# Batch 0's scores ahead of batch 1's products, own rows from the features, a later load of the weights

## The chip, the cores and the metric

One Trainium2 chip, all eight NeuronCores, one launch. Each core computes the output of 128 of the 1024 nodes in all 8 batches, and no core speaks to another. The time is that of the slowest core, in device microseconds. A core has five engines with queues of their own: TensorE (PE), VectorE (DVE), ScalarE (ACT), GpSimd (POOL) and SyncE (SP), which here only issues the transfers. They wait for one another on semaphores, and a waiting instruction holds everything behind it on its engine.

## What is computed

The reference is a graph attention layer and a mixture of eight experts, each with a residual:

```
xn  = layernorm(x);  h = xn @ W.T
e   = leaky_relu((h @ a_left)[:, :, None] + (h @ a_right)[:, None, :], 0.2)
e   = where(adj == 0, -1e9, e)
x   = x + softmax(e) @ h
xn2 = layernorm(x);  w = softmax(mean over batches(xn2) @ Wr + br)      # per node
for each of 8 experts:
    t = relu(bn(xn2 @ W1 + b1, g1, be1, m1, v1))
    t = relu(bn(t @ W2 + b2, g2, be2, m2, v2))
    y = t @ Wo + bo
out = x + sum over experts(y * w)
```

with x of 8 x 1024 x 128 and adj of 8 x 1024 x 1024 integers. `bn` is `g * (h - m) * rsqrt(v + 0.001) + b`.

## The kernel before

**Data.** A core reads all the features of a batch (`x_t`, 128 partitions by 8 tiles of 128, in pairs of tiles, 512 KB), its own 128 rows of the adjacency (`adj_t`, 512 KB) and all weights (`w_raw`, 1536 KB, loaded once). The tiles are rolled so that a core's own rows are tile 0. A second copy of the own rows of all batches (`own`, 512 KB) serves the residual alone. `x_t` has 4 slots, `adj_t` 3.

**The attention, per batch b.** DVE takes the statistics of x (`batch_stats`, 4 instructions) and eight dot products of the raw rows with the right attention vector (`node_sums`, into `r_raw`), and one with the left one (`own_sum`, into `l_raw`). POOL makes 1/sigma by a power (`rstd`, into `n_rstd`), multiplies it into `r_kept` (`node_scores`) and `l_col` (`own_score`), and scales x to `xs` (`scaled`). For batches 0 and 1 the two small products are made by DVE instead. PE spreads `r_kept` over the rows and adds the mask (`row_scores`, lines 815 and 821), ACT makes the positive part (`rising`, `slope_part`, line 440), DVE combines both and takes the row's extreme (`scores`, line 618), ACT takes exponentials (line 449), PE transposes them (835), ACT copies them (424), PE multiplies with `xs` (`attend`, 848) and projects (`project`, 856). DVE adds the own rows (`residual`, line 630, giving `x1`).

**The order.** The order on each engine is written out by hand. The row scores of batch b+1 wait for the scores of batch b (they share two PSUM banks), for `r_kept(b+1)` and for the mask. Stage s on DVE holds the scores of batch s, the statistics and dots of batch s+2, and the residual of batch s-1: three dots stand ahead of it, five behind. PE runs `output_shifts` in stages 3, 4 and 5, between the transposes and the attention; it is the first to read the weights.

**The transfers.** SP issues them in a fixed order on one queue. x(b) waits until slot b-4 has been read (`r_raw`, `xs`), adj(b) until `mask(b-3)` is made. `own` goes between adj(2) and x(3), the weights behind x(3).

**The experts.** Layer 1 is computed in three products, from weights and tokens that are split in a high and a low part. ACT makes the high part of the weights, POOL the low one (`weights_lo`, line 370), behind `scaled(7)`. Scale and shift of both layers' `bn` (`bn_s`, `bn_t`) are made by POOL at the start, around `rstd(0)`. From layer 1's first product on PE is busy nearly without a break.

Of the kernel before, what the change touches and what calls it, by code (L numbers as in the profile page):

```python
# [8 lines left out]
P = 128  # L9
# [5 lines left out]
ALU = mybir.AluOpType  # L15
# [8 lines left out]
MASKED = 2.0 ** 100  # L24

ADJ_SLOTS = 3
X_SLOTS = 4
XS_SLOTS = 3
G_SLOTS = 3
A1_SLOTS = 4  # L30
EARLY = 6

def gat_moe(nc, x_pairs, x_own, adj, smalls, weights, out):

# [2 lines left out]
    T = N // P  # L39
# [8 lines left out]
    with ctx:  # L48
        def sb(name, shape, dt=F32):
            return ctx.enter_context(nc.sbuf_tensor(name, shape, dt))  # L50

        def sem(name):
            return ctx.enter_context(nc.semaphore(name))
# [37 lines left out]
        r_kept = sb("r_kept", [P, 2, T])  # L91


        own = sb("own", [P, B, D])
        l_raw = sb("l_raw", [P, B])
        l_col = sb("l_col", [P, 2])
        adj_t = sb("adj_t", [P, ADJ_SLOTS, N], I32)
# [49 lines left out]
        small_loaded = sem("small_loaded")  # L147
        x_loaded = [sem(f"x_loaded{i}") for i in range(X_SLOTS)]
        x_first_loaded = sem("x_first_loaded")
        own_loaded = sem("own_loaded")  # L150
        adj_loaded = [sem(f"adj_loaded{i}") for i in range(ADJ_SLOTS)]
        w_loaded = sem("w_loaded")
        stored = sem("stored")
# [123 lines left out]
        @block.sync  # L277
        def _(sp):
            def load_x(b):

                if b >= X_SLOTS:
                    sp.wait_ge(r_raw_ready, b - X_SLOTS + 1)
                    sp.wait_ge(xs_ready, b - X_SLOTS + 1)
                sp.dma_start(x_t[:, b % X_SLOTS], x_pairs[b].rearrange("p t d e -> p (t d e)")).then_inc(x_loaded[b % X_SLOTS], 16)

            def load_adj(b):

                if b >= ADJ_SLOTS:
# [12 lines left out]
            load_x(2)
            load_adj(2)
            sp.dma_start(own[:], x_own).then_inc(own_loaded, 16)
            load_x(3)
            sp.dma_start(w_raw[:].rearrange("p w n -> p (w n)"), weights.rearrange("p w e n -> p (w e n)")).then_inc(w_loaded, 16)
            load_adj(3)
            for b in range(4, B):
                load_x(b)
                load_adj(b)
            sp.wait_ge(y_ready, 1)  # L310
            sp.dma_start(out.rearrange("d b f -> d (b f)")[:, half(0)], y_out[:, half(0)]).then_inc(stored, 16)
            for i in range(2):
                sp.wait_ge(y_ready, i + 2)
                sp.dma_start(out.rearrange("d b f -> d (b f)")[:, half(1)][:, quarter(i)], y_out[:, half(1)][:, quarter(i)]).then_inc(stored, 16)
            sp.wait_ge(stored, 48)

        @block.gpsimd
        def _(pool):
# [13 lines left out]
            def rstd(b):  # L332
                variance(b)
                pool.wait_ge(n_var_ready, b + 1)

                if b >= 3:
                    pool.wait_ge(r_ready, b - 2)
                    pool.wait_ge(l_ready, b - 2)
                tt(n_rstd[:, b % 3], n_var[:, b % 2], minus_half[:, 0:T], ALU.pow).then_inc(n_rstd_ready, 1)  # L339

            def node_scores(b):

                pool.wait_ge(n_rstd_ready, b + 1)
                pool.wait_ge(r_raw_ready, b + 1)
                pool.wait_ge(rb_psum, b - 1)
                tt(r_kept[:, b % 2], r_raw[:, b % 2], n_rstd[:, b % 3], ALU.mult).then_inc(r_ready, 1)

            def own_score(b):

                pool.wait_ge(lw_ready, b + 1)  # L350
                pool.wait_ge(relu_ready, b - 1)
                tt(l_col[:, b % 2:b % 2 + 1], l_raw[:, b:b + 1], n_rstd[:, b % 3, 0:1], ALU.mult).then_inc(l_ready, 1)

            def scaled(b):
# [26 lines left out]
            pool.wait_ge(bn_step, 2)  # L381
            tt(bn_s[:, E:], bn_s[:, E:], pair[1][:, E:], ALU.mult).then_inc(s2_ready, 1)
            rstd(0)
            tt(bn_s[:, 0:E], bn_t[:, 0:E], minus_half[:, 0:E], ALU.pow).then_inc(bn_step, 1)
            pool.wait_ge(bn_step, 3)
            tt(bn_s[:, 0:E], bn_s[:, 0:E], pair[1][:, 0:E], ALU.mult).then_inc(bn_step, 1)
            tt(bn_t[:], pair[2], pair[3], ALU.subtract).then_inc(bn_step, 1)
            pool.wait_ge(bn_step, 5)
            pool.wait_ge(s2_ready, 1)
            tt(bn_t[:], bn_t[:], bn_s[:], ALU.mult).then_inc(bn_step, 1)  # L390
            pool.wait_ge(bn_step, 6)
            tt(bn_t[:], bn_t[:], pair[4], ALU.add).then_inc(bn_step, 1)
            pool.wait_ge(bn_step, 7)
            nc.gpsimd.tensor_scalar(neg_t2[:], bn_t[:, E:], -1.0, 1.0, ALU.mult, ALU.mult).then_inc(bn_step, 1)
            rstd(1)
            scaled(0)
            for b in range(2, B + 1):
                if b < B:
                    rstd(b)
                    node_scores(b)  # L400
                    own_score(b)
                scaled(b - 1)
                if b in (4, 6):
                    rstd2((b - 4) // 2)
            weights_lo(0)
            rstd2(2)
            weights_lo(1)
# [14 lines left out]
        def _(act):  # L422
# [84 lines left out]
            for s in range(B):  # L507
                exponentials(s)
                if s >= 1:
                    copy_attT(s - 1)  # L510
                if s == 6:
                    act.wait_ge(shift_T_psum, 3)
                    copy(shift_T[:], shift_T_ps).then_inc(shift_T_psum_read, 1)
                if s == B - 2:
                    weights_hi(0)
                if s + 1 < B:
                    rising(s + 1)
                else:

                    act.wait_ge(bn_step, 8)  # L520
                    relu1(0)
                copy_pT(s, 0)
                copy_pT(s, 1)
                if s + 2 < B:
                    non_edges(s + 2)
                if s == B - 2:
                    weights_hi(1)
                if s in (3, 5):
                    normalise((s - 3) // 2)
                if s in (4, 6):  # L530
                    tokens_hi((s - 4) // 2)
# [36 lines left out]
        def _(dve):  # L568
# [56 lines left out]
            def residual(b):  # L625
                dve.wait_ge(rcp_ready, b + 1)
                dve.wait_ge(att_psum, b + 1)
                if b == 0:
                    dve.wait_ge(own_loaded, 16)
                v.scalar_tensor_tensor(x1_of(b), att_ps, row_rcp[:, b % 2:b % 2 + 1], own[:, b], ALU.mult, ALU.add).then_inc(x1_ready, 1)  # L630

            def x1_statistics(q):

# [105 lines left out]
            node_sums(1, range(1))  # L739
            node_sums(1, range(1, T))  # L740
            own_sum(1)
            own_score(1)
            node_scores(1)
            scores(0)
            batch_stats(2)
            node_sums(2, range(1))
# [2 lines left out]
            for s in range(1, B):  # L749

                scores(s)
                if s + 2 < B:
                    batch_stats(s + 2, range(1))
                row_reciprocal(s - 1)
                if s in (5, 7):
                    tokens_lo((s - 5) // 2)
                if s + 2 < B:
                    batch_stats(s + 2, range(1, TP))
                    node_sums(s + 2, range(1))
                    node_sums(s + 2, range(1, 3))  # L760
                    own_sum(s + 2)
                if s == B - 1:
                    normalise(2)
                residual(s - 1)
                if s == B - 1:
                    weights_scaled()
                if s + 2 < B:
                    node_sums(s + 2, range(3, T))
                if s in (2, 4, 6):
                    x1_statistics(s // 2 - 1)  # L770
                if s in (2, 4, 6):
                    x1_variance(s // 2 - 1)
                if s in (3, 5):
                    x1_offset((s - 3) // 2)
# [30 lines left out]
        def _(pe):  # L805
# [270 lines left out]
```

## Time and profile before

| | us |
|---|---|
| median of 3 runs (106.47 to 107.12) | 106.51 |
| the profiled execution | 106.91 |
| its span, slowest core (5 and 6) | 105.1 |
| span of core 0 | 104.4 |
| span of the fastest core (4) | 103.5 |

| engine | busy, us | share of the span |
|---|---|---|
| PE | 91.0 | 87% |
| DVE | 72.9 | 69% |
| ACT | 61.4 | 58% |
| POOL | 50.6 | 48% |

The profile is of core 6. A share is an average over stages that have different limits: in the first 19 us PE waits, from about 57 us on it hardly does. So the chain of waits and the instructions in order of time say more than these shares. A start time and a duration stand first in each of their rows; brackets behind an instruction hold how long its engine stood idle before it, and what ended that.

### The profile page before, as it was taken

The numbers are of one execution on the slowest core, as the hardware profiler recorded it, in microseconds if no ns is written. First come the engines' busy times: TensorE is split into PE (matmuls) and PEld (weight loads), VectorE is DVE, ScalarE is ACT, GpSimd is POOL, SyncE is SP. The second block draws the span as 40 slices with busy tenths as digits, with TensorE's granted clock in tenths as the row PEclk, the third lists the DMA queues.
The fourth block names the chain that finished last, engine by engine and source line by source line (L and its number), as shares of the span: only waits on it lengthen the run. The fifth ranks groups of instructions, "written<-read, shape, count | busy, mean of one in ns | idle before, by whom it ended". The sixth has DMA issues, their size and how long they took to land.

```text
span 105.1 us, 1738 instructions; the slowest of 8 cores (103.5 to 105.1 us)
## 1 busy us (share of the span) xinstructions
PE 91.0 (87%) x509; PEld 71.6 (68%) x509; DVE 72.9 (69%) x283; ACT 61.4 (58%) x102; POOL 50.6 (48%) x67
## 2 busy tenths in 40 slices
PE   3539680799988899999997999999999999999990
PEld 3439570779787889798876896767555475767660
DVE  0078939969498999799918853252648777789870
ACT  4005570469697899979999856889720242322200
POOL 4079997295587888867999870750000000000000
PEclk9999999557999999999999999999999999999999
DMA  0998999989853828000000000000000000002002
GB/s 30 212 269 257 357 302 362 329 287 356 278 207 50 352 55 351 6 3 0 0 0 0 6 0 0 0 0 0 0 0 0 0 6 0 0 0 103 0 0 100
DMA packets 3321, 11.24 MB, mean 107 GB/s; under 512 B 368, under 2 KB 752, under 8 KB 3184
## 3 DMA queue, kind: packets, MB, share of 16 engines
q1 hardware_dynamic: 3312, 11.13, 33.0%
q8 instruction: 4, 0.07, 0.2%
q14 instruction: 5, 0.04, 0.2%
HBM read 10.61 MB, written 0.52 MB: 106 GB/s over the span
## 4 chain that ended last, share of the span: by engine, by line
PE 69%; POOL 9%; issue 6%; ACT 5%; DMA 4%; DVE 3%; SPq 0%; DVEq 0%; ACTq 0%; POOLq 0%
PE bank L848 14%; PE bank L914 12%; PE bank L815 6%; PE bank L835 5%; PE bank L921 5%; DMA small<-smalls 4%; PE bank L898 4%; PE bank L900 4%; PE bank L899 4%; POOL n_rstd L339 3%; PE bank L821 3%; ACT probsT L424 2%; PE bank L928 2%; PE bank L925 2%; PE bank L926 2%
## 5 line engine op out<-in xcount | busy, mean ns | idle before, releaser
L480 ACT ACTIVATE a<-bank,bn_t,bn_s 128x512 f32<-128x512 f32 x16 | 12.4, 778 | 16.6 <-PE bank L900 16.6
L848 PE MATMUL bank<-probsT,xs 128*128 128x128 f32 x128 | 16.8, 286 | 2.0 <-ACT probsT L424 1.9
L848 PEld LDWEIGHTS bank<-probsT,xs 128*128 128x128 f32 x128 | 15.7, 199 | 3.1 <-issue 3.0
L914 PE MATMUL bank<-a,w_raw 128*128 128x512 f32 x30 | 15.4, 595 | 0.0
L578 DVE BATCH_NORM_STATS2 n_stats<-x_t 128x6 f32<-128x256 f32 x32 | 11.6, 412 | 5.4 <-DMA x_t<-x_pairs 5.4
L359 POOL TENSOR_TENSOR xs<-x_t,n_rstd 128x1024 f32<-128x1024 f32 x8 | 15.2, 1901 | 0.2 <-issue 0.2
L584 DVE CUSTOM_DVE_ANT_0 y_out<-x_t,wr_b 128x128 f32<-128x128 f32 x64 | 14.6, 285 | 0.5 <-ACT wr_b L498 0.5
L339 POOL TENSOR_TENSOR n_rstd<-n_var,minus_half 128x8 f32<-128x8 f32 x8 | 14.0, 1750 | 0.7
L815 PE MATMUL bank<-ident,r_kept 128*128 128x128 f32 x64 | 9.3, 293 | 3.7 <-DVE neg_max L618 3.6
L440 ACT ACTIVATE slope_part<-bank,l_col 128x1024 f32<-128x1024 f32 x8 | 8.9, 1117 | 4.7 <-PE bank L821 4.7
L449 ACT ACTIVATE probs<-score,neg_max 128x1024 f32<-128x1024 f32 x8 | 9.2, 1151 | 4.0 <-DVE neg_max L618 4.0
L815 PEld LDWEIGHTS bank<-ident,r_kept 128*128 128x128 f32 x64 | 7.9, 150 | 4.1 <-issue 4.0
L898 PE MATMUL bank<-xT_hi,w_hi 128*128 128x512 f32 x16 | 10.5, 657 | 0.0
L618 DVE CUSTOM_DVE_ANT_0 score<-bank,slope_part 128x1024 f32<-128x1024 f32 x8 | 9.7, 1216 | 0.9 <-ACT slope_part L440 0.9
L431 ACT ACTIVATE mask<-adj_t,big 128x1024 bf16<-128x1024 int32 x8 | 9.2, 1151 | 1.2 <-DMA adj_t<-adj 1.2
L835 PE MATMUL bank<-ident,probs 128*128 128x128 f32 x64 | 9.2, 291 | 0.0
L424 ACT ACTIVATE probsT<-bank 128x512 f32<-128x512 f32 x16 | 8.8, 597 | 0.1
L680 DVE SCALAR_TENSOR_TENSOR a_g<-bank,neg_t,route_b 128x512 f32<-128x512 f32 x9 | 6.8, 750 | 2.6 <-PE bank L914 1.9
L835 PEld LDWEIGHTS bank<-ident,probs 128*128 128x128 f32 x64 | 8.1, 152 | 0.5 <-issue 0.5
L630 DVE SCALAR_TENSOR_TENSOR x<-bank,row_rcp,own 128x128 f32<-128x128 f32 x8 | 2.8, 350 | 7.2 <-PE bank L856 5.7
L680 DVE SCALAR_TENSOR_TENSOR a_g<-a,neg_t,route_b 128x512 f32<-128x512 f32 x6 | 4.3, 750 | 4.9 <-PE bank L921 2.6
L826 PE MATMUL bank<-ident 128*128 128x128 f32 x30 | 5.7, 358 | 1.6 <-POOL ident L324 1.6
(125 smaller groups left out, 171.1 us busy)
## 6 DMA issues: line engine op xcount, KB each, us to landing
adj_t<-adj SPq DMA_DIRECT2D x8, 512.0 KB, 9.7
x_t<-x_pairs SPq DMA_DIRECT2D x7, 512.0 KB, 6.3
w_raw<-weights SPq DMA_DIRECT2D x1, 1536.0 KB, 18.9
x_t<-x_pairs SPq DMA_DIRECT2D x2, 256.0 KB, 4.7
own<-x_own SPq DMA_DIRECT2D x1, 512.0 KB, 12.7
out_T<-y_out SPq DMA_DIRECT2D x1, 256.0 KB, 2.7
out_T<-y_out SPq DMA_DIRECT2D x2, 128.0 KB, 1.9
small<-smalls SPq DMA_DIRECT2D x1, 117.0 KB, 4.5
```

Of the source, the lines that this page charges most:

```text
L339: tt(n_rstd[:, b % 3], n_var[:, b % 2], minus_half[:, 0:T], ALU.pow).then_inc(n_rstd_ready, 1)
L359: tt(xs[:, b % XS_SLOTS].rearrange("p (t e) d -> p t e d", e=2), pair_view(x_t[:, b % X_SLOTS]), n_rstd[:, b % 3].rearrange("p (t e) -> p ...
L424: return nc.scalar.activation(dst, src, ACT.Copy)
L480: nc.scalar.activation(a1[:, k % A1_SLOTS], bank[:, k % 2], ACT.Relu, bias=bn_t[:, e:e + 1], scale=bn_s[:, e:e + 1]).then_inc(a1_ready, 1)
L578: last = v.bn_stats(n_stats[:, b % 2, t], x_t[:, b % X_SLOTS, t * 2 * D:(t + 1) * 2 * D])
L584: return v.tensor_tensor_reduce(products, pair_view(x_t[:, b % X_SLOTS])[:, t // 2, t % 2], weights, 1.0, 0.0, ALU.mult, ALU.add, out)
L680: v.scalar_tensor_tensor(a2_g[:, k % G_SLOTS].rearrange("p (b f) -> p b f", f=P), values.rearrange("p (b f) -> p b f", f=P), neg_t2[:, e:e ...
L815: mm(rb[:, t * P:(t + 1) * P], r_kept[:, b % 2, t:t + 1].to_broadcast([P, P]), ident[:], start=(t % 4 == 0), stop=False, is_transpose=True)
L835: last = nc.tensor.transpose(bank[:, 2 + h, t * P:(t + 1) * P], probs[:, b % 2, q * P:(q + 1) * P], ident[:])
L848: last = mm(attT_ps, xs[:, b % XS_SLOTS, t], probsT[:, b % 2, t * P:(t + 1) * P], start=(t == 0), stop=(t == T - 1))
L898: mm(bank[:, k % 2], w1_hi[:, cols], xT_hi[:, half(h)], start=True, stop=False)
L914: mm(bank[:, 2 + k % 2], w_raw[:, 1, e * P:(e + 1) * P], a1[:, k % A1_SLOTS], start=True, stop=True).then_inc(z2_ready, 1)
```

## The change

- DVE no longer makes `l_col(1)` and `r_kept(1)`; POOL does, behind `rstd(1)` and ahead of `scaled(0)`. The scores of batch 0 stand directly behind the dots of batch 1.
- POOL makes at the start only what layer 2 and the output shifts need. Scale and shift of layer 1 are made behind `scaled(7)`, ahead of `weights_lo(0)`.
- `own` is gone. The residual reads tile 0 of the batch's slot of `x_t`. There are 5 slots, and x(b) also waits for the residual of batch b-5.
- The weights are issued behind x(5).
- Five dots, no longer three, stand ahead of the residual.

```diff
-X_SLOTS = 4
+X_SLOTS = 5
...
                 if b >= X_SLOTS:
                     sp.wait_ge(r_raw_ready, b - X_SLOTS + 1)
                     sp.wait_ge(xs_ready, b - X_SLOTS + 1)
+                    sp.wait_ge(x1_ready, b - X_SLOTS + 1)
...
             load_adj(2)
-            sp.dma_start(own[:], x_own).then_inc(own_loaded, 16)
             load_x(3)
+            load_adj(3)
+            load_x(4)
+            load_adj(4)
+            load_x(5)
             sp.dma_start(w_raw[:].rearrange("p w n -> p (w n)"), weights.rearrange("p w e n -> p (w e n)")).then_inc(w_loaded, 16)
-            load_adj(3)
-            for b in range(4, B):
+            load_adj(5)
+            for b in (6, 7):
                 load_x(b)
                 load_adj(b)
...
             rstd(0)
-            tt(bn_s[:, 0:E], bn_t[:, 0:E], minus_half[:, 0:E], ALU.pow).then_inc(bn_step, 1)
+
+            tt(bn_t[:, E:], pair[2][:, E:], pair[3][:, E:], ALU.subtract).then_inc(bn_step, 1)
...
+            rstd(1)
+            node_scores(1)
+            own_score(1)
+            scaled(0)
+            pool.wait_ge(bn_step, 5)
             nc.gpsimd.tensor_scalar(neg_t2[:], bn_t[:, E:], -1.0, 1.0, ALU.mult, ALU.mult).then_inc(bn_step, 1)
-            rstd(1)
-            scaled(0)
             for b in range(2, B + 1):
...
+            tt(bn_s[:, 0:E], bn_t[:, 0:E], minus_half[:, 0:E], ALU.pow).then_inc(bn_step, 1)
+            pool.wait_ge(bn_step, 7)
+            tt(bn_t[:, 0:E], pair[2][:, 0:E], pair[3][:, 0:E], ALU.subtract).then_inc(bn_step, 1)
...
-                    act.wait_ge(bn_step, 8)
+                    act.wait_ge(bn_step, 11)
                     relu1(0)
...
-                v.scalar_tensor_tensor(x1_of(b), att_ps, row_rcp[:, b % 2:b % 2 + 1], own[:, b], ALU.mult, ALU.add).then_inc(x1_ready, 1)
+                v.scalar_tensor_tensor(x1_of(b), att_ps, row_rcp[:, b % 2:b % 2 + 1], pair_view(x_t[:, b % X_SLOTS])[:, 0, 0], ALU.mult, ALU.add).then_inc(x1_ready, 1)
...
             own_sum(1)
-            own_score(1)
-            node_scores(1)
             scores(0)
...
-                    node_sums(s + 2, range(1, 3))
+                    node_sums(s + 2, range(1, 5))
                     own_sum(s + 2)
...
-                    node_sums(s + 2, range(3, T))
+                    node_sums(s + 2, range(5, T))
...
-                pe.wait_ge(bn_step, 8)
+                pe.wait_ge(bn_step, 5)
```

On DVE, from the left dot of batch 1 (`xw_one`) to the first dot of batch 2, before:

```order
L584 ISA xw_one,l_raw<-x_t,Wc_views 128x128
L584 ISA l_raw 128x1
L605 TENSOR_SCALAR l_col<-l_raw,n_rstd 128x1
L611 TENSOR_TENSOR r_kept<-r_raw,n_rstd 128x8
L618 ISA score,neg_max<-bank,slope_part 128x1024
L618 ISA neg_max 128x1
L578 BN_STATS n_stats<-x_t 128x6 x4
```

and now:

```order
L597 ISA xw_one,l_raw<-x_t,Wc_views 128x128
L597 ISA l_raw 128x1
L631 ISA score,neg_max<-bank,slope_part 128x1024
L631 ISA neg_max 128x1
L591 BN_STATS n_stats<-x_t 128x6 x4
```

The two products that wait for POOL's `n_rstd` are gone from between the dots and the scores.

On POOL, behind the last two batches' `xs`, before:

```order
L359 TENSOR_TENSOR xs<-x_t,n_rstd 128x1024 x2
L370 TENSOR_TENSOR w_lo<-w_raw,w_hi 128x512
L366 TENSOR_TENSOR x_rstd<-x_var,minus_half 128x2
L370 TENSOR_TENSOR w_lo<-w_raw,w_hi 128x512
L413 TENSOR_TENSOR xn_sum<-xn 128x128
```

and now:

```order
L363 TENSOR_TENSOR xs<-x_t,n_rstd 128x1024 x2
L409 TENSOR_TENSOR bn_s<-bn_t,minus_half 128x8
L411 TENSOR_TENSOR bn_t<-small 128x8
L413 TENSOR_TENSOR bn_s<-bn_s,small 128x8
L415 TENSOR_TENSOR bn_t<-bn_t,bn_s 128x8
L417 TENSOR_TENSOR bn_t<-bn_t,small 128x8
L374 TENSOR_TENSOR w_lo<-w_raw,w_hi 128x512
L370 TENSOR_TENSOR x_rstd<-x_var,minus_half 128x2
L374 TENSOR_TENSOR w_lo<-w_raw,w_hi 128x512
```

Five instructions have come in ahead of the first low part of the weights and of the 1/sigma of batches 4 and 5.

On SP, from adj(2) to adj(5), before:

```order
L290 DMA adj_t<-adj 128x1024
L303 DMA own<-x_own 128x1024
L284 DMA x_t<-x_pairs 128x1024
L305 DMA w_raw<-weights 128x3072
L290 DMA adj_t<-adj 128x1024
L284 DMA x_t<-x_pairs 128x1024
L290 DMA adj_t<-adj 128x1024
L284 DMA x_t<-x_pairs 128x1024
L290 DMA adj_t<-adj 128x1024
```

and now:

```order
L289 DMA adj_t<-adj 128x1024
L283 DMA x_t<-x_pairs 128x1024
L289 DMA adj_t<-adj 128x1024
L283 DMA x_t<-x_pairs 128x1024
L289 DMA adj_t<-adj 128x1024
L283 DMA x_t<-x_pairs 128x1024
L307 DMA w_raw<-weights 128x3072
L289 DMA adj_t<-adj 128x1024
```

The weights have moved behind two more batches of x and adj, and x(6) now comes behind them.

## Rows read from the trace of the kernel before

**Rows 1.** The page's first line: the profiled execution.
```profile
span 105.1 us, 1738 instructions; the slowest of 8 cores (103.5 to 105.1 us)
```

**Rows 2.** Spans and granted clock of the cores, 0 and 6.
```profile
core 0: 104.4 us, clock 0.984
...
core 6: 105.1 us, clock 0.968
```

**Rows 3.** Chain of waits, core 6: start us, us, what.
```profile
14.15 1.66 POOL n_rstd L339
...
16.04 1.65 DVE r_kept L611
...
18.98 1.94 PE bank L815 x8
```

**Rows 4.** Instructions in time, core 6: start, us, engine, idle before in brackets.
```profile
13.73 0.28 DVE L584 CUSTOM_DVE_ANT_0 xw_one<-x_t,Wc_views 128x128 f32<-128x128 f32 x1
...
13.86 1.12 ACT L440 ACTIVATE slope_part<-bank,l_col 128x1024 f32<-128x1024 f32 x1 [0.78 <-PE bank L821]
...
15.77 1.90 POOL L359 TENSOR_TENSOR xs<-x_t,n_rstd 128x1024 f32<-128x1024 f32 x1
...
17.61 1.21 DVE L618 CUSTOM_DVE_ANT_0 score<-bank,slope_part 128x1024 f32<-128x1024 f32 x1
...
18.98 1.94 PE L815 MATMUL bank<-ident,r_kept 128*128 128x128 f32 x8 [3.59 <-DVE neg_max L618]
...
21.78 0.28 DVE L584 CUSTOM_DVE_ANT_0 xw_one<-x_t,Wc_views 128x128 f32<-128x128 f32 x1
...
26.09 1.04 PE L815 MATMUL bank<-ident,r_kept 128*128 128x128 f32 x8
...
27.59 1.12 ACT L440 ACTIVATE slope_part<-bank,l_col 128x1024 f32<-128x1024 f32 x1 [1.03 <-PE bank L821]
...
31.20 1.04 PE L815 MATMUL bank<-ident,r_kept 128*128 128x128 f32 x8
```

**Rows 5.** The page's slices: PE's granted clock in tenths, GB/s moved.
```profile
PEclk9999999557999999999999999999999999999999
...
GB/s 30 212 269 257 357 302 362 329 287 356 278 207 50 352 55 351 6 3 0 0 0 0 6 0 0 0 0 0 0 0 0 0 6 0 0 0 103 0 0 100
```

**Rows 6.** Instructions in time, core 0: start, us, engine.
```profile
14.56 1.11 ACT L440 ACTIVATE slope_part<-bank,l_col 128x1024 f32<-128x1024 f32 x1 [0.77 <-PE bank L821]
...
18.91 0.30 PE L815 MATMUL bank<-ident,r_kept 128*128 128x128 f32 x1 [2.82 <-DVE neg_max L618]
...
25.19 1.04 PE L815 MATMUL bank<-ident,r_kept 128*128 128x128 f32 x8
```

**Rows 7.** Instructions in time, core 6: parameter power, batch 3's residual, the tail.
```profile
10.08 1.63 POOL L384 TENSOR_TENSOR bn_s<-bn_t,minus_half 128x8 f32<-128x8 f32 x1
...
44.03 0.35 DVE L630 SCALAR_TENSOR_TENSOR x<-bank,row_rcp,own 128x128 f32<-128x128 f32 x1 [0.72 <-PE bank L856]
...
55.22 1.27 POOL L370 TENSOR_TENSOR w_lo<-w_raw,w_hi 128x512 fp32r<-128x512 f32 x1
...
57.77 1.22 DVE L654 TENSOR_SCALAR xn<-x,x_stats,x_rstd 128x128 f32<-128x128 f32 x2
...
58.04 0.48 PE L898 MATMUL bank<-xT_hi,w_hi 128*128 128x512 f32 x1
...
60.65 0.38 PE L875 MATMUL bank<-ident,xn 128*128 128x128 f32 x2
```

**Rows 8.** The first uses of weights and x(6); transfers issued at 13.12 and 36.82.
```profile
38.94 0.73 PE L966 MATMUL bank<-bn_t,w_raw 128*128 128x1 f32 x6
...
40.99 0.42 DVE L578 BATCH_NORM_STATS2 n_stats<-x_t 128x6 f32<-128x256 f32 x1
...
adj_t<-adj SPq DMA_DIRECT2D x1, 512.0 KB, 13.5
...
x_t<-x_pairs SPq DMA_DIRECT2D x1, 512.0 KB, 4.3
```

More of the change, by code:

```diff
@@ L31, with gat_moe @@
 EARLY = 6
-def gat_moe(nc, x_pairs, x_own, adj, smalls, weights, out):
+def gat_moe(nc, x_pairs, adj, smalls, weights, out):
     B, _, TP, D, _ = x_pairs.shape
@@ L91, in gat_moe @@
         r_kept = sb("r_kept", [P, 2, T])
-        own = sb("own", [P, B, D])
         l_raw = sb("l_raw", [P, B])
@@ L149, in gat_moe @@
         x_first_loaded = sem("x_first_loaded")
-        own_loaded = sem("own_loaded")
         adj_loaded = [sem(f"adj_loaded{i}") for i in range(ADJ_SLOTS)]
@@ L344, in node_scores @@
                 pool.wait_ge(r_raw_ready, b + 1)
-                pool.wait_ge(rb_psum, b - 1)
+                if b >= 2:
+                    pool.wait_ge(rb_psum, b - 1)
                 tt(r_kept[:, b % 2], r_raw[:, b % 2], n_rstd[:, b % 3], ALU.mult).then_inc(r_ready, 1)
@@ L350, in own_score @@
                 pool.wait_ge(lw_ready, b + 1)
-                pool.wait_ge(relu_ready, b - 1)
+                if b >= 2:
+                    pool.wait_ge(relu_ready, b - 1)
                 tt(l_col[:, b % 2:b % 2 + 1], l_raw[:, b:b + 1], n_rstd[:, b % 3, 0:1], ALU.mult).then_inc(l_ready, 1)
@@ L383, in _ @@
             rstd(0)
-            tt(bn_s[:, 0:E], bn_t[:, 0:E], minus_half[:, 0:E], ALU.pow).then_inc(bn_step, 1)
+            tt(bn_t[:, E:], pair[2][:, E:], pair[3][:, E:], ALU.subtract).then_inc(bn_step, 1)
             pool.wait_ge(bn_step, 3)
-            tt(bn_s[:, 0:E], bn_s[:, 0:E], pair[1][:, 0:E], ALU.mult).then_inc(bn_step, 1)
-            tt(bn_t[:], pair[2], pair[3], ALU.subtract).then_inc(bn_step, 1)
-            pool.wait_ge(bn_step, 5)
[L389 to L393, printed above, removed]
+            pool.wait_ge(s2_ready, 1)
+            tt(bn_t[:, E:], bn_t[:, E:], bn_s[:, E:], ALU.mult).then_inc(bn_step, 1)
+            pool.wait_ge(bn_step, 4)
+            tt(bn_t[:, E:], bn_t[:, E:], pair[4][:, E:], ALU.add).then_inc(bn_step, 1)
+            rstd(1)
+            node_scores(1)
+            own_score(1)
+            scaled(0)
+            pool.wait_ge(bn_step, 5)
             nc.gpsimd.tensor_scalar(neg_t2[:], bn_t[:, E:], -1.0, 1.0, ALU.mult, ALU.mult).then_inc(bn_step, 1)
-            rstd(1)
-            scaled(0)
             for b in range(2, B + 1):
@@ L404, in _ @@
                     rstd2((b - 4) // 2)
+            tt(bn_s[:, 0:E], bn_t[:, 0:E], minus_half[:, 0:E], ALU.pow).then_inc(bn_step, 1)
+            pool.wait_ge(bn_step, 7)
+            tt(bn_t[:, 0:E], pair[2][:, 0:E], pair[3][:, 0:E], ALU.subtract).then_inc(bn_step, 1)
+            pool.wait_ge(bn_step, 8)
+            tt(bn_s[:, 0:E], bn_s[:, 0:E], pair[1][:, 0:E], ALU.mult).then_inc(bn_step, 1)
+            pool.wait_ge(bn_step, 9)
+            tt(bn_t[:, 0:E], bn_t[:, 0:E], bn_s[:, 0:E], ALU.mult).then_inc(bn_step, 1)
+            pool.wait_ge(bn_step, 10)
+            tt(bn_t[:, 0:E], bn_t[:, 0:E], pair[4][:, 0:E], ALU.add).then_inc(bn_step, 1)
             weights_lo(0)
@@ L627, in residual @@
                 dve.wait_ge(att_psum, b + 1)
-                if b == 0:
-                    dve.wait_ge(own_loaded, 16)
-                v.scalar_tensor_tensor(x1_of(b), att_ps, row_rcp[:, b % 2:b % 2 + 1], own[:, b], ALU.mult, ALU.add).then_inc(x1_ready, 1)
+                v.scalar_tensor_tensor(x1_of(b), att_ps, row_rcp[:, b % 2:b % 2 + 1], pair_view(x_t[:, b % X_SLOTS])[:, 0, 0], ALU.mult, ALU.add).then_inc(x1_ready, 1)
             def x1_statistics(q):
@@ L1066 @@
         adj_rows = adj[:, rows].reshape(B, P, tiles, P)[:, :, order].reshape(B, P, N)
-        in_maps.append(dict(x_pairs=np.ascontiguousarray(x_pairs), x_own=np.ascontiguousarray(x[:, rows].transpose(1, 0, 2)),
+        in_maps.append(dict(x_pairs=np.ascontiguousarray(x_pairs),
                             adj=np.ascontiguousarray(adj_rows), smalls=smalls, weights=weights))
```

## The prediction, made before the changed kernel ran

> **What bounds the kernel now.** First the spans. The profiled execution took 106.91 us, its slowest core, 6, 105.1 us, core 0 104.4 us [rows 1, 2]; so 1.8 us lie around the span. The median of the runs is 106.51 us, 0.4 us below the profiled one: sums below are made against 106.91 and then lowered by 0.4.
>
> Second the chain of waits. From 24 us on it is almost only TensorE (PE); the first 19 us are waits. The last of them counts here: GpSimd (POOL) ends the power that gives `n_rstd(1)` at 15.80, VectorE (DVE) multiplies it into `r_kept` for 1.65 us, then come the scores of batch 0 and only then PE [rows 3]. The reader is to see that DVE's dots of batch 1 are over at 14.0 (13.73 + 0.28) and ScalarE (ACT) has the slopes of batch 0 at 14.98 (13.86 + 1.12), after which nothing that the scores of batch 0 read is missing; yet they start at 17.61, behind two products for batch 1 [rows 4]. PE stands for 3.59 us before the row scores of batch 1, and its clock falls to half meanwhile (1.2 of 2.4 GHz): of the 40 slices of 2.63 us the eighth and ninth show 5, the tenth 7, all others 9 [rows 4, 5].
>
> Third the beat of the batches. From the row scores of batch 1 (18.98) to those of batch 2 (26.09) pass 7.11 us, from those to batch 3's (31.20) 5.11 [rows 4]. The 2.00 us between are the half clock. Core 0 pays less: 18.91 to 25.19, 6.28 us [rows 6].
>
> **The start (a gain).** The two products leave DVE's queue. The scores of batch 0 then wait for the slopes alone: 15.00 instead of 17.61 on core 6, and with the 1.37 us from their start to PE's (17.61 to 18.98) PE starts at 16.4 instead of 18.98, 2.6 us earlier [rows 4]. The other condition is `r_kept(1)`, now made by GpSimd: five of the parameter steps ahead of the second power are gone, three narrow ones (0.2 us and a gap each, about 0.8 us) take their place, so the power starts when batch 1's statistics are there (nine dots of about 0.21 us ahead of 14.0, so 12.1, and 0.3 for `n_var`) instead of at 14.15, and ends near 14.1; `r_kept` is there near 14.4, `l_col` near 14.6, 1.8 us before PE wants them. `xs(0)`, 1.90 us [rows 4], then runs to 16.5; it is needed near 19.5.
>
> On core 0 the slopes come later, 14.56 + 1.11 = 15.67 [rows 6], since its first adjacency landed late; its scores can start at 15.7 and PE at 17.1 instead of 18.91: a gain of 1.8 only. **That core becomes the slowest**, and the forecast must go by it.
>
> **The clock (a gain).** The gap of PE shrinks from 3.59 us to about 1.0 (it begins at 18.98 - 3.59 = 15.39). Rows of either level: at half, 7.11 us (core 6) or 6.28 (core 0) from batch to batch, at full 5.11. I take full, a gain of 2.0 and of 1.17 us. The stage can run that fast if DVE follows: from the end of the scores of batch 0 (17.61 + 1.21 = 18.8 before, 16.2 now) statistics and nine dots last to 22.06 (21.78 + 0.28) before, thus 3.3 us, to 19.5 now. Slopes of batch 1 are there at 16.4 + 1.50 (26.09 to 27.59) + 1.1 = 19.0; the scores run 19.5 to 20.7, PE wants them at 16.4 + 5.1 = 21.5. So the next stage starts at 21.5 on core 6 (26.09 before: 4.6 earlier) and at 17.1 + 5.1 = 22.2 on core 0 (25.19: 3.0 earlier).
>
> The Trainium skill (TensorE: Matmul & The Clock Gate, "HAM oscillation") says that an idle TensorE is throttled and starts its next work at half clock. Here the rows agree for the gap of 3.59 us; what it does after one of 1.0 us, and after a second of about 0.8 us while PE waits for the probabilities, is the first rival below.
>
> **Batches 1 to 6 (a small gain).** Two more dots stand before each residual, two fewer behind. Where DVE idled for the projection, 0.72 us at batch 3 [rows 7], 0.43 us of dots fill the hole; scores of batch 5 end 0.43 us earlier, but PE's work ahead ends only 0.25 us before its present start. Gain 0.25 us; from there ACT sets the pace, and no more is taken. The own rows read from `x_t` instead of `own`: same instruction, same count, one operand PSUM; nothing between 0 and the 0.35 us that one takes is visible, I take 0.
>
> **The loads (cover gets thin, cost 0).** On SP's queue `own` (0.52 MB) is gone; x(4) and adj(4) come some microseconds earlier; x(5) waits for the first residual instead of for `xs(1)`, about 23.7 us on core 6 (2.2 us behind the row scores of batch 2: mask, projection and the residual itself); the weights (1.57 MB) come right behind it at about 24.1, and adj(5) and x(6) queue behind them. A batch of x loaded into an empty queue lands 4.3 us after issue, so x(5) near 28.0. At 287 to 362 GB/s (the sixth to tenth slice of [rows 5], with a full queue) the weights add 4.3 to 5.5 us, 0.52 MB 1.4 to 1.8. Landings: weights 32.3 to 33.5, adj(5) 33.7 to 35.3, x(6) 35.1 to 37.1. Needed, each 4.6 us before its present use: weights by the output shifts, 38.94 - 4.6 = 34.3; x(6) by its statistics, 40.99 - 4.6 = 36.4 [rows 8]. So most values of the range cost nothing, the end of it 0.7 us. I take 0, since the middle of the range leaves 0.3, and keep 0.7. x(7) follows a beat of 5.1 us later, into a queue that is empty again.
>
> The Trainium skill (DMA: Bandwidth & Descriptors, "Queues, rings and completion order") says that each DMA engine consumes one queue's descriptors in ring order. The trace agrees: adj(3), issued at 13.12 behind the weights, took 13.5 us although it is a third of their size [rows 8]. That is the rule that speaks against this place of the weights: by a queue without order adj(5) and x(6) would not notice them, and the 0.7 us would be 0.
>
> **The tail on GpSimd (a loss).** The first layer's scale and shift, five instructions, now stand between `xs(7)` and `weights_lo(0)`: a power of 1.63 us and four of 0.20 us with 0.08 us between, 2.8 us in all [rows 7]. The low part of the weights is made from 55.22 to 56.49, right behind `xs(7)`. Layer 1's first product starts at 58.04 [rows 7], 1.55 us after it. In the time of the trace before, less the 0.43 us by which GpSimd is earlier there: 54.8 + 2.8 + 1.27 = 58.9, against 57.8 at which PE comes. PE waits 1.1 us. Behind it PE is the chain's bound to the end, so it is paid in full. `x1_rstd` of batches 4 and 5 also comes later (59.6), and with it the normalisation on DVE, whose result PE takes 2.6 us behind that first product (58.04 to 60.65), thus at 61.5. In the rows it took 1.22 us for its two instructions, while `weights_lo(1)` ran beside it [rows 7]; done at 60.9 to 61.5 it just fits.
>
> The Trainium skill (SBUF — State Buffer, "Reading the diagram") says that DVE in a two-port mode and GpSimd exclude each other for the whole instruction; by that the later value, 61.5, holds and leaves PE nothing: a normalisation that loses another GpSimd instruction to the lock would cost up to 0.7 us. This goes into the upper end.
>
> **Sum.** Core 6: -2.6 - 2.0 - 0.25 + 1.15 = -3.7, to 101.4. Core 0: -1.8 - 1.17 - 0.25 + 1.15 = -2.1, to 102.3. The slowest then has 102.3: 102.3 + 1.8 = 104.1 against 106.91, and 103.7 us against the median 106.51.
>
> **Rivals.**
> (a) The clock falls all the same. For: PE is busy little between 12 and 19 us even after the change. Against: those same thin microseconds stand in slices 5 to 7 of [rows 5], at 9. Price: the stage takes 6.28 (core 0) to 7.11 us (core 6): both cores come to 103.5 and 103.4; 104.9 us. Chance 0.15.
> (b) A transfer becomes the wait in stages 3 and 4. For: margins of a microsecond or two. Price: the 0.7 us, or twice that on a slow core: 104.4 to 105.1. Chance 0.12.
> (c) The tail costs nothing, since GpSimd gets ahead of the other engines, or core 0's late adjacency was chance of one execution and all cores gain as core 6 does. 103.7 - 1.15 = 102.5 or 101.4 + 1.8 - 0.4 = 102.8, both together 101.7. Chance 0.2.
> (d) The other side: **the weights arrive really late**. PE is stopped in its own queue by the output shifts of batch 3, in front of the whole attention of that batch. From a landing of 34.3 us on every microsecond is paid; the gain of 2.8 us is gone at 37.1, slower by over 1% begins at 38.2, 107.6 us. That means 2.09 MB (x(5) and weights) in 14.5 us, 144 GB/s, where the thinnest full slice shows 287. All eight cores load at once then as now, which is what keeps it alive. Chance 0.03.
> (e) The change doesn't reach PE: another input of the row scores is late (`r_kept(1)` behind GpSimd's work), gain under 1 us: 105.6 or more. GpSimd was computed 1.8 us early. Chance 0.05.
> Forecast itself: 0.45.
>
> **Numbers.** The likeliest is 103.7 us. The range reaches down to (c), short of both its halves together, and up to (a) and most of (b): 102.4 to 105.0. About 1% is what can be told from no change, that is below 105.4 for faster. (a), (b), (c) and the forecast are all faster, 0.92 together; I give 0.90 for faster, 0.07 for same (most of (e), a double of (a) and (b)), 0.03 for slower (d).
>
> **What would show it.** Scores of batch 0 right after the slopes, near 15.0 (core 0: 15.7); PE's row scores of batch 1 near 16.4 (17.1); clock 1.00 from 16 to 25 us; 5.1 us to batch 2's; no DVE or PE wait named x_t or w_raw from 30 to 42 us; a PE wait of about 1 us for `weights_lo(0)` near 55 us. Wrong it is if PE's second stage still takes over 6 us, if a load stands in the waits, or if the GpSimd block hides.

## The result, and the profile after

By its ratio the changed kernel is faster by 1.2%: the ratio of its time to the time before is 0.9878, with an interval of 0.9845 to 0.991. On the base of 106.51 us that is 105.2 us, where 103.7 was forecast and 105.0 was the upper end. The profiled execution took 106.63 us. The ratio is taken over the executions within 1.5% of the fastest of their kernel, and of the changed one these are only five of 20 (104.90 to 106.35 us; the profiled one is not among them, though neither of its dies is held back), while over all 20 its median is 106.81 us, as that of the kernel before. In each of the 20 the fastest core needs 99.5 to 100.3 us and the slowest 103.1 to 111.8: what differs is how long single cores are held back.

First the page: spans, the granted clock by core, the clock and GB/s in slices of 2.62 us, and the chain by line. They answer to [rows 1], [rows 2] and [rows 5].

```profile
span 104.8 us, 1738 instructions; the slowest of 8 cores (99.8 to 104.8 us)
...
PEclk9999999999999959999999999999999999999999
...
GB/s 28 177 289 300 291 319 288 333 25 30 294 230 269 363 297 291 50 0 0 0 0 0 6 0 0 0 0 0 0 0 0 6 0 0 0 0 100 3 0 100
...
DMA x_t<-x_pairs 16%; PE bank L923 12%; PE bank L857 6%; PE bank L930 5%; PE bank L907 4%; PE bank L824 4%; POOL xs L363 4%; PE bank L909 4%; PE bank L908 4%; DVE n_stats L591 3%; ACT slope_part L453 3%; DVE y_out L597 3%; DVE score L631 2%; PE bank L830 2%; PE bank L937 2%
```

and the cores of that execution:

```profile
core 0: 103.6 us, clock 0.984
...
core 3: 99.9 us, clock 1.000
core 4: 99.8 us, clock 1.000
...
core 6: 100.3 us, clock 1.000
core 7: 104.8 us, clock 0.982
```

The two fives and the seven in the clock's row at 18 to 26 us are gone; a new 5 stands at the 15th slice, 37 to 39 us. The GB/s row has a hole at the ninth and tenth slice (25 and 30), where [rows 5] has 287 and 356 GB/s. And 16% of the chain that ended last is a transfer of x; no transfer of x or of the weights is among the shares of that chain before. The cores are no longer within 1.6 us of each other: 99.8 to 104.8.

So a core that no transfer holds and one that a transfer holds must be read apart. Core 3 (span 99.9) in order of time:

```profile
14.91 1.06 PE L824 MATMUL bank<-ident,r_kept 128*128 128x128 f32 x8 [1.00 <-DVE neg_max L631]
...
20.05 1.04 PE L824 MATMUL bank<-ident,r_kept 128*128 128x128 f32 x8
...
30.27 1.04 PE L824 MATMUL bank<-ident,r_kept 128*128 128x128 f32 x8
...
33.52 2.02 PE L857 MATMUL bank<-probsT,xs 128*128 128x128 f32 x16
35.38 1.04 PE L824 MATMUL bank<-ident,r_kept 128*128 128x128 f32 x8
...
41.03 1.04 PE L824 MATMUL bank<-ident,r_kept 128*128 128x128 f32 x8
...
49.96 2.02 PE L857 MATMUL bank<-probsT,xs 128*128 128x128 f32 x16 [0.59 <-ACT probsT L437]
52.91 0.47 PE L907 MATMUL bank<-xT_hi,w_hi 128*128 128x512 f32 x1 [0.92 <-POOL w_lo L374]
```

Nothing is in its way. The row scores of batch 1 are at 14.91, those of batch 2 at 20.05, of 4, 5 and 6 at 30.27, 35.38 and 41.03; L857 is the attention (of batch 3 at 33.52, of batch 6 at 49.96), L907 the first product of layer 1. Core 7 (span 104.8), the same lines and what its DVE and ACT wait for:

```profile
31.50 1.04 PE L824 MATMUL bank<-ident,r_kept 128*128 128x128 f32 x8
...
35.36 0.83 PE L975 MATMUL bank<-bn_t,w_raw 128*128 128x1 f32 x6 [1.18 <-DMA w_raw<-weights]
36.05 3.63 PE L857 MATMUL bank<-probsT,xs 128*128 128x128 f32 x16
39.48 1.11 PE L824 MATMUL bank<-ident,r_kept 128*128 128x128 f32 x8
...
45.83 1.06 PE L824 MATMUL bank<-ident,r_kept 128*128 128x128 f32 x8 [0.93 <-DVE neg_max L631]
...
57.86 0.47 PE L907 MATMUL bank<-xT_hi,w_hi 128*128 128x512 f32 x1 [1.05 <-POOL w_lo L374]
```

```profile
36.63 1.15 ACT L444 ACTIVATE mask<-adj_t,big 128x1024 bf16<-128x1024 int32 x1 [1.53 <-DMA adj_t<-adj]
...
40.31 0.43 DVE L591 BATCH_NORM_STATS2 n_stats<-x_t 128x6 f32<-128x256 f32 x1 [4.46 <-DMA x_t<-x_pairs]
```

PE is 1.23 us later than on core 3 at the row scores of batch 4 (31.50 against 30.27), since its start was later. In the next stage it waits 1.18 us for the weights, behind which the attention of batch 3 starts 2.53 us later (36.05 against 33.52); the attention itself then runs at half the clock, 3.63 instead of 2.02 us, and the row scores of batch 5 are 4.10 us later (39.48 against 35.38). Next, the statistics of batch 6 stand 4.46 us for x(6); most of this lies beside PE's delay, and 0.70 us more comes through at the row scores of batch 6 (45.83 against 41.03, 4.80). From there the distance stays: 4.95 us at the first product of layer 1 (57.86 against 52.91), 4.9 at the end. So of the 4.9 us between the two cores 1.2 are the start, 1.3 the wait for the weights, 1.6 the half clock behind that wait, 0.7 x(6).

The transfers of this execution by core, from the issues and the times to landing of the trace:

| core | weights issued | landed | x(6) issued | landed | PE waits for weights | DVE waits for x(6) | span |
|---|---|---|---|---|---|---|---|
| 0 | 23.7 | 35.2 | 28.2 | 37.8 | 1.5 | 2.4 | 103.6 |
| 1 | 23.0 | 31.9 | 27.7 | 35.8 | 0 | 0.9 | 100.4 |
| 2 | 23.5 | 34.3 | 28.2 | 38.7 | 0.6 | 3.3 | 103.3 |
| 3 | 22.9 | 31.7 | 27.4 | 34.9 | 0 | 0.3 | 99.9 |
| 4 | 22.6 | 30.9 | 27.3 | 33.5 | 0 | 0 | 99.8 |
| 5 | 24.1 | 34.6 | 28.4 | 37.9 | 0.7 | 2.3 | 102.5 |
| 6 | 23.2 | 31.2 | 27.7 | 35.0 | 0 | 0 | 100.3 |
| 7 | 23.9 | 35.3 | 28.6 | 40.3 | 1.2 | 4.5 | 104.8 |

All cores issue within 1.5 us of each other. Core 4 brings the 3.15 MB of x(5), weights, adj(5) and x(6) in from 22.26 to 33.5, 280 GB/s; core 7 from 23.55 to 40.3, 188 GB/s. The landing of the weights parts the cores without exception: by 31.9, a span of at most 100.4; from 34.3 on, of at least 102.5.

The cores also fall into pairs, 0/1, 2/3, 4/5 and 6/7: in each of the four the core that issues x(5) and the weights later, by 0.6 to 1.4 us, is the late one. It hardly receives anything while its partner's x(5) comes in (landed at 26.0 on core 1). Core 0 and then core 1, from 24 to 26 us, with GB/s last in the row:

```profile
24.00:26.00 2.00, 1.89 (x17) 1.93 (x18) 2.00 (x7) 2.00 (x3) 2.00 (x3) 1.00 0.20 20
...
24.00:26.00 2.00, 2.00 (x20) 2.00 (x19) 2.00 (x10) 2.00 (x3) 1.69 (x2) 1.00 0.97 356
```

Core 0 had issued its x(5) at 23.31 and the weights at 23.68. Over all 20 executions the spans of the two cores of a pair differ by 3.0 us in the median. What holds the later one up the runs don't show.

Last the two rows that the two long landings rest on, transfers of core 7 issued at 23.92 and at 28.62:

```profile
w_raw<-weights SPq DMA_DIRECT2D x1, 1536.0 KB, 11.4
...
x_t<-x_pairs SPq DMA_DIRECT2D x1, 512.0 KB, 11.7
```

### The profile page after: what moved, and what is told of

Its sections match the earlier page's. It is cut to its first block, busy times and chain, and to the rows that moved or that the text cites. A ratio compares the mean times of both kernels' runs of the same rounds, so it can differ in the third digit from the quotient of the medians.

```text
span 104.8 us, 1738 instructions; the slowest of 8 cores (99.8 to 104.8 us)
## 1 busy us (share of the span) xinstructions
PE 90.2 (86%) x509; PEld 71.6 (68%) x509; DVE 71.7 (68%) x281; ACT 61.3 (58%) x102; POOL 50.5 (48%) x72
## 4 chain that ended last, share of the span: by engine, by line
PE 56%; DMA 16%; DVE 12%; POOL 7%; ACT 4%; issue 2%; DVEq 0%; SPq 0%; POOLq 0%
DMA x_t<-x_pairs 16%; PE bank L923 12%; PE bank L857 6%; PE bank L930 5%; PE bank L907 4%; PE bank L824 4%; POOL xs L363 4%; PE bank L909 4%; PE bank L908 4%; DVE n_stats L591 3%; ACT slope_part L453 3%; DVE y_out L597 3%; DVE score L631 2%; PE bank L830 2%; PE bank L937 2%
## 5 line engine op out<-in xcount | busy, mean ns | idle before, releaser
L857 PE MATMUL bank<-probsT,xs 128*128 128x128 f32 x128 | 17.7, 297 | 2.9 <-ACT probsT L437 2.8
L857 PEld LDWEIGHTS bank<-probsT,xs 128*128 128x128 f32 x128 | 16.5, 208 | 3.8 <-issue 3.7
L907 PE MATMUL bank<-xT_hi,w_hi 128*128 128x512 f32 x16 | 10.5, 656 | 1.0 <-POOL w_lo L374 1.0
L824 PE MATMUL bank<-ident,r_kept 128*128 128x128 f32 x64 | 8.8, 283 | 1.9 <-DVE neg_max L631 1.9
L844 PE MATMUL bank<-ident,probs 128*128 128x128 f32 x64 | 8.3, 273 | 0.0
L844 PEld LDWEIGHTS bank<-ident,probs 128*128 128x128 f32 x64 | 7.3, 141 | 0.2 <-ACT probs L462 0.2
L923 PEld LDWEIGHTS bank<-a,w_raw 128*128 128x128 f32 x30 | 5.4, 190 | 2.1 <-issue 1.4
```

What stands on the lines that cost most here:

```text
L824: mm(rb[:, t * P:(t + 1) * P], r_kept[:, b % 2, t:t + 1].to_broadcast([P, P]), ident[:], start=(t % 4 == 0), stop=False, is_transpose=True)
L844: last = nc.tensor.transpose(bank[:, 2 + h, t * P:(t + 1) * P], probs[:, b % 2, q * P:(q + 1) * P], ident[:])
L857: last = mm(attT_ps, xs[:, b % XS_SLOTS, t], probsT[:, b % 2, t * P:(t + 1) * P], start=(t == 0), stop=(t == T - 1))
L907: mm(bank[:, k % 2], w1_hi[:, cols], xT_hi[:, half(h)], start=True, stop=False)
L923: mm(bank[:, 2 + k % 2], w_raw[:, 1, e * P:(e + 1) * P], a1[:, k % A1_SLOTS], start=True, stop=True).then_inc(z2_ready, 1)
```

## The experiments

The theory after this reading (A): the compute side gives what was forecast, and it is the load side, the weights issued at 24 us in front of adj(5) and x(6), that gives about half of it back. Its rivals: starting earlier makes every transfer late by itself (B), and x(6) is late since its slot is freed by the residual (C). Four kernels, each timed against the kernel before (106.58 us there), all on one chip.

### e1: the compute side alone

Against the changed kernel:

```diff
-X_SLOTS = 5
+X_SLOTS = 4
-                    sp.wait_ge(x1_ready, b - X_SLOTS + 1)
...
             load_adj(2)
+            sp.dma_start(own[:], x_own).then_inc(own_loaded, 16)
             load_x(3)
+            sp.dma_start(w_raw[:].rearrange("p w n -> p (w n)"), weights.rearrange("p w e n -> p (w e n)")).then_inc(w_loaded, 16)
             load_adj(3)
...
-                    node_sums(s + 2, range(1, 5))
+                    node_sums(s + 2, range(1, 3))
```

> The kernel before with the compute side of the change alone: scores of batch 0 directly behind batch 1's dots, the two products of batch 1 on GpSimd, layer 1's scale and shift behind xs(7). The copy of the own rows, four slots, three dots ahead of the residual and the weights behind x(3) stay as before. Theory A (the late weights and x(6) are what the change lost): no PE or DVE wait for w_raw or x_t between 25 and 45 us on any core, all cores within 99.5 to 102 us, 102.5 to 103.5 us in all, ratio to before 0.965. Theory B (starting earlier makes every transfer too late by itself, wherever the weights stand): the statistics of batch 4 or 5 wait 2 us or more for x_t on half the cores, slowest core 103 to 105, ratio 0.985 to 1.0.

Measured: 106.26 us, ratio 0.9955 (0.9922 to 0.9989). The waits of DVE and ACT on core 0 (span 104.5) in order of time, and the transfer of x(4) issued at 16.35:

```profile
29.24 0.43 DVE L589 BATCH_NORM_STATS2 n_stats<-x_t 128x6 f32<-128x256 f32 x1 [2.88 <-DMA x_t<-x_pairs]
...
27.44 1.15 ACT L442 ACTIVATE mask<-adj_t,big 128x1024 bf16<-128x1024 int32 x1 [1.83 <-DMA adj_t<-adj]
...
x_t<-x_pairs SPq DMA_DIRECT2D x1, 512.0 KB, 12.9
```

The clock is 0.984 to 1.000 and the start is early, and yet 0.5% is all that is left. x(4) is wanted at 26.4 and lands at 29.2; before, on the same core, it landed at 29.0 (17.69 and 11.3) and its statistics began at 29.45. On the eight cores the statistics of batch 4 wait 1.9 to 3.3 us, the mask behind them 1.4 to 2.7. Theory A expected no wait here and 0.965; it falls in this form. What B expected of this kernel came, down to the number: the start that was won is lost at the first transfer that does not come earlier with it. The change's load side is therefore not a loss that was added to a gain; without something of the kind there is no gain.

### e2: the load side alone

Against the kernel before:

```diff
-X_SLOTS = 4
+X_SLOTS = 5
...
+                    sp.wait_ge(x1_ready, b - X_SLOTS + 1)
...
-            sp.dma_start(own[:], x_own).then_inc(own_loaded, 16)
             load_x(3)
+            load_adj(3)
+            load_x(4)
+            load_adj(4)
+            load_x(5)
             sp.dma_start(w_raw[:].rearrange("p w n -> p (w n)"), weights.rearrange("p w e n -> p (w e n)")).then_inc(w_loaded, 16)
-            load_adj(3)
...
```

> The kernel before with the load side of the change alone: no copy of the own rows, five slots, x(5) behind the first residual, the weights behind x(5). Compute order as before. The first residual ends at about 28.2 us, so the weights are issued near 28.5 and land 11 us later near 40. Theory A: the output shifts of batch 3 come at 38.9, so PE waits 1 to 2 us for w_raw and the statistics of batch 6 wait for x_t by 2 to 5 us on the slower core of each pair; 108 to 110 us, ratio 1.02 to 1.03. Theory B (loads matter only because the start is earlier): under 0.5 us of waits, ratio 1.00.

Measured: 109.61 us, ratio 1.0276 (1.0219 to 1.0334). Core 1, the slowest (107.7), waits of PE and DVE:

```profile
40.22 0.94 PE L966 MATMUL bank<-bn_t,w_raw 128*128 128x1 f32 x6 [1.98 <-DMA w_raw<-weights]
...
44.15 0.43 DVE L580 BATCH_NORM_STATS2 n_stats<-x_t 128x6 f32<-128x256 f32 x1 [3.93 <-DMA x_t<-x_pairs]
```

Here theory A's numbers came on the slowest core: 1.98 us for the weights on PE, 3.93 for x(6) on DVE. The load side costs 2.8% by itself, though nothing started earlier. B has no room for that. The waits differ by core as in the changed kernel: none on cores 0 and 2 (spans 103.7 and 103.2), 0.26 and 0.66 us for the weights on cores 3 and 4, and up to this on core 1.

### e3: the weights behind adj(4), ahead of x(5)

Against the changed kernel:

```diff
             load_adj(4)
+            sp.dma_start(w_raw[:].rearrange("p w n -> p (w n)"), weights.rearrange("p w e n -> p (w e n)")).then_inc(w_loaded, 16)
             load_x(5)
-            sp.dma_start(w_raw[:].rearrange("p w n -> p (w n)"), weights.rearrange("p w e n -> p (w e n)")).then_inc(w_loaded, 16)
             load_adj(5)
```

> The changed kernel with the weights issued behind adj(4), ahead of x(5), instead of behind x(5): one line moved. They then fill the queue that was nearly empty from 21 to 25 us. Theory A: weights land near 27 to 28, x(5) near 30, x(6) near 34, no wait over 0.5 us for w_raw or x_t after 20 us; all cores within 99.5 to 102, 102.3 to 103.3 us, ratio 0.965. Theory C (x(6) waits since its slot is freed by the residual, not because of the weights ahead of it): the statistics of batch 6 still wait 2 to 4 us on every second core, 104.5 to 106.

Measured: 103.80 us, ratio 0.9724 (0.9672 to 0.9777), the best of all. The page of its slowest core, then that core's first uses of batches 5 and 6 and of the weights:

```profile
span 101.6 us, 1738 instructions; the slowest of 8 cores (99.8 to 101.6 us)
...
PEclk9999999999999999999999999999999999999999
...
GB/s 17 225 219 242 327 340 266 355 311 290 319 245 306 106 340 84 0 0 0 0 0 6 0 0 0 0 0 0 0 0 6 0 0 0 0 0 103 3 0 103
```

```profile
31.18 0.42 DVE L591 BATCH_NORM_STATS2 n_stats<-x_t 128x6 f32<-128x256 f32 x1
...
36.13 0.41 DVE L591 BATCH_NORM_STATS2 n_stats<-x_t 128x6 f32<-128x256 f32 x1
...
34.38 0.73 PE L975 MATMUL bank<-bn_t,w_raw 128*128 128x1 f32 x6
```

and its transfers issued at 16.54 and 29.00:

```profile
w_raw<-weights SPq DMA_DIRECT2D x1, 1536.0 KB, 12.2
...
x_t<-x_pairs SPq DMA_DIRECT2D x1, 512.0 KB, 4.7
```

The hole in the GB/s row, ninth and tenth slice, is filled (311, 290), the clock's row has no 5, the cores lie within 1.8 us. No core waits for a transfer between 14 and 60 us. x(6) is freed by the same residual as in the changed kernel, issued at 29.0, and lands 4.7 us later, at 33.7, where core 7 of the changed kernel had 11.7 us (over the eight cores 4.1 to 5.1 us, against 6.2 to 11.7): theory C is out. So is B as a rule for every place of the weights, since this kernel starts as early and no transfer is late. The two cores of a pair now differ by 0.6 us in the median. The ratio is that of the forecast (103.7 of 106.51, 0.974), which had put the transfers at nothing. Against what was expected of e3 the time is 0.5 us above the range, the ratio 0.7% above; the slowest core of an execution is at 101.6 to 102.5 us, so the cores still differ by 2 us. Core 0 is last in the one shown and begins last: its scores of batch 0 start at 15.14, 1.3 us later than on core 6 of the changed kernel, behind a first adjacency that landed late. The weights land at 28.7 (16.54 and 12.2), x(5) at 31.1, and its statistics start at 31.18: here too the queue has nothing to spare.

### e4: the weights behind x(3)

Against the changed kernel:

```diff
             load_x(3)
+            sp.dma_start(w_raw[:].rearrange("p w n -> p (w n)"), weights.rearrange("p w e n -> p (w e n)")).then_inc(w_loaded, 16)
             load_adj(3)
             load_x(4)
             load_adj(4)
             load_x(5)
-            sp.dma_start(w_raw[:].rearrange("p w n -> p (w n)"), weights.rearrange("p w e n -> p (w e n)")).then_inc(w_loaded, 16)
```

> The changed kernel with the weights at their place of before, behind x(3) and ahead of adj(3). Theory A: as good as e3 at x(6), but adj(3) and x(4) come behind 1.57 MB: adj(3) near 25 (needed near 25), x(4) near 26.5 (needed at 25.3): about 1 to 2 us of waits for adj_t and x_t at batches 3 and 4 on some cores, 103.5 to 104.5 us, ratio 0.975. Theory B: like the changed kernel, 105 or more.

Measured: 104.27 us, ratio 0.9795 (0.9712 to 0.9879). Core 3 (span 101.1), the one wait of DVE for a transfer:

```profile
25.96 0.43 DVE L591 BATCH_NORM_STATS2 n_stats<-x_t 128x6 f32<-128x256 f32 x1 [1.92 <-DMA x_t<-x_pairs]
```

As expected for A: x(4) is late by 1.0 to 1.9 us on all cores, a mask waits 0.7 to 1.3 us for its adjacency on three, and nothing later is late. Against e1, with the weights in the same place, the copy of the own rows (0.52 MB) is no longer ahead, and x(4) has its own slot: issued at 11.9 instead of 16.4. These, and five dots instead of three, are what lies between 0.9955 and 0.9795; none of them was tried alone.

Together: with the same compute side the place of the weights gives 0.9878 (behind x(5)), 0.9795 (behind x(3)), 0.9724 (behind adj(4)). The first, timed in another session than the other two, differs from the last beyond both intervals; e4 overlaps with both. The theory that is left is A with a sharper edge: each tile has a time at which it is wanted and a number of bytes in front of it, and moving the start up by 3 to 5 us moves the wanted times of all of them; of the three places tried, 1.57 MB fits best where the queue would run empty.

## Why the prediction missed

**The start: right.** PE's row scores of batch 1 came 4.00 us behind the end of the slopes before (14.98 to 18.98). The rows of core 6, changed kernel:

```profile
12.69 1.11 ACT L453 ACTIVATE slope_part<-bank,l_col 128x1024 f32<-128x1024 f32 x1 [0.78 <-PE bank L830]
...
13.84 1.22 DVE L631 CUSTOM_DVE_ANT_0 score<-bank,slope_part 128x1024 f32<-128x1024 f32 x1
14.07 0.20 POOL L349 TENSOR_TENSOR r_kept<-r_raw,n_rstd 128x8 f32<-128x8 f32 x1
...
15.22 1.06 PE L824 MATMUL bank<-ident,r_kept 128*128 128x128 f32 x8 [1.00 <-DVE neg_max L631]
...
20.35 1.04 PE L824 MATMUL bank<-ident,r_kept 128*128 128x128 f32 x8
```

The scores start at 13.84, right behind the slopes (12.69 + 1.11), `r_kept(1)` is made on GpSimd at 14.07, and PE starts at 15.22, 1.42 us behind the slopes: 2.58 us saved, 2.6 was the term.

**The clock: right here, by the traces alone.** 15.22 to 20.35 is 5.13 us; the term had 5.11. The gap ahead of it, 1.00 us (1.44 on core 5), did not lower the clock on any core. No run kept the gap away from the kernel before without the earlier start, so what share is the clock's is read, not tried.

**Batches 1 to 6: the number right, by luck, its reason not shown.** From the row scores of batch 5 to the attention of batch 6 core 3 needs 14.58 us (35.38 to 49.96), before it was 14.85 on core 6 (41.42 to 56.27): 0.27 us, 0.25 was the term. But the term was put down to the five dots, and e1 has three and gains as much. Its core 0:

```profile
39.90 1.04 PE L824 MATMUL bank<-ident,r_kept 128*128 128x128 f32 x8
...
54.45 2.02 PE L857 MATMUL bank<-probsT,xs 128*128 128x128 f32 x16 [0.59 <-ACT probsT L435]
```

That is 14.55 us; e2, three dots too and the compute side of before, has 14.84 on core 0 (40.02 to 54.86). So the five dots are not needed for it; what on the compute side gives it stays open.

**The tail on GpSimd: right.** Layer 1's first product comes 2.95 us behind the start of batch 6's attention on core 3 (49.96 to 52.91), 1.77 before (56.27 to 58.04): 1.18 us, against 1.15. Behind it both kernels need 47.0 to 47.1 us to the end, so it is paid in full. The normalisation on DVE:

Core 3, DVE:

```profile
53.45 1.71 DVE L665 TENSOR_SCALAR xn<-x,x_stats,x_rstd 128x128 f32<-128x128 f32 x2 [1.90 <-POOL x_rstd L370]
```

It waited 1.90 us for the 1/sigma, then took 1.71 us for two instructions that take 0.60 at 61.41, where GpSimd is all but still, and was done at 55.16; PE asked at 55.47, so 0.3 us was left of the slack. The lock that the Trainium skill tells of (SBUF — State Buffer, "Reading the diagram") shows in these numbers.

**The sum for an undisturbed core: right.** Core 6 was forecast at 101.4 us and had 100.3; its slopes of batch 0 ended 1.2 us earlier in this execution (13.80 against 14.98), which is the difference.

**The loads, "I take 0, and keep 0.7": wrong, and with it the total.** The step that failed is the term of the transfers. It put the weights' landing at 32.3 to 33.5 and x(6)'s at 35.1 to 37.1; the table has 30.9 to 35.3 and 33.5 to 40.3. Each landing was reckoned as the bytes in front, divided by the 287 to 362 GB/s of one core's slices, while from issue to landing it came to 188 to 280 GB/s by core, and the slowest core decides. Two things lie between. The later core of a pair received next to nothing for about its first 2 us. And bytes moved are not bytes in order: from the issue of x(5) to the landing of x(6) core 7 moved 253 GB/s, 4.2 MB, of which 3.15 MB stood up to x(6); the other 1.1 MB can only be adj(6) and x(7), issued behind it at 29.00 and 33.92. On core 4 it was 315 GB/s and 0.4 MB. The width of the landings was to be seen before the run, in the landing of the weights on other cores: 16.4 us after issue on core 4, 19.0 on core 0, a spread that cost nothing there since nobody waited. A second thing had no price at all: behind adj(4) the queue runs empty until the first residual and a little beyond, near 5 us on core 7 (21 to 26) and near 3 on core 4 (20 to 23), much of the 4.3 to 5.5 us that the weights need. The prediction named "an empty queue" as a reason for a short landing of x(5), and did not ask what the time was worth. Third, a wait of PE was priced at its length; with the clock that falls behind it, 1.3 us became 2.9 on core 7.

**The rivals.** (b), a transfer becomes the wait, is what happened; it had a chance of 0.12 and prices up to 1.4 us where up to 3.6 were paid. (d) named the mechanism and the place that cost PE most, the output shifts of batch 3, and put the landing it would need for a slower kernel at 38.2; the latest was 35.3. The sentence that core 0 becomes the slowest, since its adjacency comes late, was wrong: the order of the cores was set by the weights. (a) came, but elsewhere: the clock held at the start and fell behind the wait for the weights. (e) did not happen, the start reached PE on every core.

**The rule on ring order** (the Trainium skill, DMA: Bandwidth & Descriptors, "Queues, rings and completion order") spoke against this place of the weights, and e3 shows it in the kernel: with the same slots and the same release of x(6), the landing falls from 11.7 us (core 7) to 4.7 (core 0 of e3) when the weights go ahead. That the weights stand in front was rightly reckoned with; how long they would take to land was not.

## What to carry to other kernels

A kernel that starts earlier wants everything earlier: for each transfer write down when it is wanted after the change and how many bytes stand in front of it on its queue, and look for the stretch in which the queue is empty, for that is where a large load goes. Take the times from issue to landing on the slowest core, not the GB/s of the one whose page is shown, and the spread of one transfer's landing over the cores as the size of the risk. A tile read in place instead of from a copy saves its load, but ties the slot to a later reader; here that was harmless as soon as nothing large stood behind it.

## What was not expected of the hardware

A short wait can cost the clock. Core 7 of the changed kernel, stretches of 1 us; behind the length stand the busy times of PE, its weight loads, DVE, ACT and POOL, and the last three columns are PE's clock, the DMA share and GB/s:

```profile
33.00:34.00 1.00, 1.00 (x11) 0.99 (x9) 1.00 (x10) 0.99 (x1) 1.00 (x1) 1.00 0.71 201
34.00:35.00 1.00, 0.18 (x2) 0.00 (x0) 1.00 (x9) 1.00 (x3) 0.76 (x3) 1.00 0.85 324
35.00:36.00 1.00, 0.64 (x6) 0.64 (x6) 0.85 (x2) 0.10 (x1) 0.87 (x1) 1.00 1.06 401
36.00:37.00 1.00, 1.00 (x7) 1.00 (x7) 0.00 (x0) 0.37 (x1) 1.00 (x1) 0.60 1.29 332
37.00:38.00 1.00, 1.00 (x7) 1.00 (x7) 0.00 (x0) 1.00 (x2) 0.03 (x1) 0.50 0.81 246
...
39.00:40.00 1.00, 1.00 (x9) 1.00 (x8) 0.00 (x0) 0.97 (x3) 0.00 (x0) 0.69 0.91 336
```

PE stood 1.18 us for the weights, at the end of a stretch in which it had been busy, and within a microsecond of starting again had half the clock, for 3.4 us; on core 0 the same after 1.50 us, and on core 1 of e2 after 1.98 us (3.55 us for the attention instead of 2.02). On cores 2 and 5, with waits of 0.56 and 0.65 us, the clock stayed at 1.00, and so it did on every core after the gap of 1.00 to 1.44 us at 15 us. What tells these cases apart the runs don't show. On core 7 it made the transfer that was late on PE's queue more than twice as dear as its wait.
